# Four expert walks, one-hots a tile ahead, router work before the features, and reordered first loads in a fused attention and expert kernel

### Which function is being tuned?

```python
xn = layernorm(x)                                  # x: 4 x 8192 x 1024, f32
# s: linear attention (16 heads of 64) and a dense layer of hidden size 4096
h = layernorm(xn) * g1 + b1
q, k, v = split(h @ qkv_w.T)
q, k = elu(q) + 1, elu(k) + 1
kv, ksum = einsum('bhnd,bhne->bhde', k, v), k.sum(2)
a = einsum('bhnd,bhde->bhne', q, kv) / (q . ksum + 1e-6)
y = xn + a @ proj_w.T + proj_b
s = y + gelu(layernorm(y, g2, b2) @ fc1_w.T + fc1_b) @ fc2_w.T + fc2_b
# r: 2 shared experts (middle 512) and the top 2 of 16 routed ones (middle 256)
r = shared(xn) + sum_top2(weight * (silu(xn @ wg_e) * (xn @ wu_e)) @ wd_e)
out = x + s * silu(r)
```

### What was edited?

The list of routed tiles is walked in four walks of 22, 22, 14 and 21 tiles, with a weight buffer each; a load waits for the last use of that walk's buffer. The first three weight loads and two token gathers are issued near the end of the second stage. The eight loads of the first dense layer's weights, of 16 KB a partition each, are cut in two and begin at routed tile 8 instead of 4. The three first tiles of x are loaded ahead of the value weights. The casts of the key weights are shared by ScalarE and VectorE, and VectorE centres both halves before the first statistics. The one-hot products of a tile are consumed at the end of the next; the multiplied one-hots move to GpSimd, which makes two per slot, and VectorE makes one. VectorE's router work and one-hots of a tile stand between the tile's keys and its features. Rows of the projected key-value product are spread over six steps instead of four, and GpSimd makes the diagonal of a token group at the start of eight steps. Buffers and banks are renamed to match. The diff is cut to its core.

```diff
@@ -115,8 +115,9 @@
...
 
-UNITS = [("k_mean", 0, 0), ("k_mean", 0, 1), ("k_bias", 0, 0), ("k_bias", 0, 1), ("rw_mean", 0, 0)]
-UNITS += [("k", t, h) for h in range(2) for t in range(4)]
+UNITS = [("k_mean", 0, 0), ("k_bias", 0, 0), ("k_bias", 0, 1), ("k_mean", 0, 1)]
+UNITS += [("k", t, 0) for t in range(4)]
+UNITS += [("k", 0, 1), ("k", 1, 1), ("rw_mean", 0, 0), ("k", 2, 1), ("k", 3, 1)]
 for _t in range(4):
...
@@ -166,8 +167,22 @@
...
 
-WALKS = [0, 27, 53]
-TILE = [WALKS[s % 3] + s // 3 for s in range(RT)]
+
+WALK_LEN = [22, 22, 14, 21]
+WALKS = [sum(WALK_LEN[:b]) for b in range(4)]
+STEPS = [(b, r) for r in range(max(WALK_LEN)) for b in range(4) if r < WALK_LEN[b]]
+TILE = [WALKS[b] + r for b, r in STEPS]
+BUF = [b for b, r in STEPS]
+SHORT_END = STEPS.index((2, WALK_LEN[2] - 1))
+LAST_USE = {}
+for _s, (_b, _r) in enumerate(STEPS):
+    LAST_USE[_s] = STEPS.index((_b, _r - 1)) if _r else None
+
+FC1_AT = {8 + 4 * n: n for n in range(12)}
+FC1_AT.update({SHORT_END + 3 + 4 * n: 12 + n for n in range(4)})
+
+
+KV_ROWS = {6: (0, 3), 7: (3, 6), 8: (6, 9), 9: (9, 12), 10: (12, 14), 11: (14, 16)}
 
...
@@ -262,9 +277,9 @@
...
     rq = Mem(nc, zw, zr).alloc("rq", [128, 80 * 16], F32)
-    Zo = Mem(nc, zw + 6 * KB, zw + 10 * KB)
-    ohl = [Zo.alloc(f"ohl{i}", [128, 128], BF16) for i in range(4)]
-    ohh = [Zo.alloc(f"ohh{i}", [128, 160], BF16) for i in range(4)]
+    Zo = Mem(nc, zw + 6 * KB, zw + 12 * KB)
+    ohl = [Zo.alloc(f"ohl{i}", [128, 256], BF16) for i in range(8)]
+    ohh = [Zo.alloc(f"ohh{i}", [128, 80], BF16) for i in range(8)]
     Za = Mem(nc, zr, ztop)
...
@@ -322,12 +337,13 @@
...
     Zc = Mem(nc, zr, ztop)
-    wrb = [Zc.alloc("wrb0", [128, 6144], BF16)]
+    wrb = [Zc.alloc(f"wrb{i}", [128, 6144], BF16) for i in range(2)]
+    wrb += [Mem(nc, yreg + 48 * KB, yreg + 64 * KB).alloc("wrb2", [128, 6144], BF16)]
+    xg = [Zc.alloc(f"xg{i}", [128, D], BF16) for i in range(4)]
+    wrb += [Zc.alloc("wrb3", [128, 6144], BF16)]
     xgt = [Zc.alloc(f"xgt{i}", [128, D], BF16) for i in range(2)]
-    xg = [Zc.alloc(f"xg{i}", [128, D], BF16) for i in range(4)]
     sr = [Zc.alloc(f"sr{i}", [128, 256], BF16) for i in range(2)]
     mr = [Zc.alloc(f"mr{i}", [128, 256], BF16) for i in range(2)]
-    wrb += [Zc.alloc(f"wrb{i}", [128, 6144], BF16) for i in (1, 2)]
     sgs = [Zc.alloc(f"sgs{i}", [128, 512], BF16) for i in range(2)]
...
@@ -397,14 +413,13 @@
...
 
-        load_x(0)
+        for t in range(3):
+            load_x(t)
         e.dma_start(out=_t3(rwf.ap(), 16), in_=_rows(rw)).then_inc(
             *count("rw_load", "rw_loaded", by=16))
-        load_x(1)
         for k in range(8):
...
                 *count(f"wv_load{k}", "wv_loaded", k, by=16))
-        load_x(2)
         for i, (dst, src) in enumerate([(row, d_row), (identf, d_identf), (trib, d_tri), (blk, d_blk), (iotab, d_iota),
...
@@ -665,12 +683,15 @@
...
                 prepare_q()
-            if IDS_AT <= tile < IDS_AT + 16:
-                for n in range(4 * (tile - IDS_AT), 4 * (tile - IDS_AT) + 4):
+            if IDS_AT < tile < IDS_AT + 17:
+                for n in range(4 * (tile - IDS_AT) - 4, 4 * (tile - IDS_AT)):
                     w.wait_ge("slot_low", n)
                     w.wait_ge("slot_high", n)
-                    t.matmul(pb[7][:, 260:420], ohl[n % 4].ap(), ohh[n % 4].ap(), start=False,
-                             stop=False).then_inc(*count("pe", "ids", n))
+                    for part in range(2):
+                        last = t.matmul(pb[7][:, 260 + 80 * part:340 + 80 * part],
+                                        ohl[n % 8].ap()[:, part * 128:(part + 1) * 128],
+                                        ohh[n % 8].ap(), start=False, stop=False)
+                    last.then_inc(*count("pe", "ids", n))
             if tile in SBC_AT:
...
@@ -758,8 +779,8 @@
...
                 turn_kv()
-            if 6 <= s < 10:
-                for r in range(4 * (s - 6), 4 * (s - 6) + 4):
+            if s in KV_ROWS:
+                for r in range(*KV_ROWS[s]):
                     project_kv(r)
...
@@ -937,19 +958,23 @@
...
         count.marks["replicated",] = ("dve", count.now["dve"])
+        for k in range(1, 8, 2):
+            w.wait_ge("wk_loaded", k)
+            v.tensor_copy(wk.ap()[:, k * D:(k + 1) * D], wf_at("k", k)).then_inc(
+                *count("dve", "wk_cast", k))
 
...
             v.scalar_tensor_tensor(_t3(rwb.ap(), 16),
-                                   pb[4][:, 0:16].unsqueeze(1).broadcast_to((128, 8, 16)),
+                                   pb[PLACE["rw_mean", 0, 0] % 5][:, 0:16].unsqueeze(1).broadcast_to((128, 8, 16)),
                                    -1.0 / D, _t3(rwf.ap(), 16), op0=ALU.mult, op1=ALU.add).then_inc(
...
 
-            weights, bank = (wk, pb[h]) if kind == "k" else (wv, pb[5 + h])
+            weights, bank = (wk, pb[3 * h]) if kind == "k" else (wv, pb[5 + h])
             w.wait_ge("mean", kind, 7, h)
...
@@ -1014,28 +1039,29 @@
...
         centre("k", 0)
-        centre_router()
-        for t in range(3):
-            stats(t)
+        centre("k", 1)
+        stats(0)
         keys(0, 0)
-        centre("k", 1)
+        stats(1)
         features(0, 0)
         norm(0)
+        keys(1, 0)
+        stats(2)
+        features(1, 0)
+        keys(2, 0)
+        norm(1)
+        keys(0, 1)
+        features(2, 0)
+        keys(1, 1)
+        norm(2)
+        features(0, 1)
+        centre_router()
         stats(3)
-        keys(1, 0)
-        keys(2, 0)
-        features(1, 0)
-        norm(1)
-        features(2, 0)
         keys(3, 0)
-        keys(0, 1)
+        features(1, 1)
         features(3, 0)
-        keys(1, 1)
-        features(0, 1)
-        norm(2)
-        features(1, 1)
+        keys(2, 1)
         centre("v", 0)
-        keys(2, 1)
         keys(3, 1)
...
@@ -1117,7 +1143,7 @@
...
                     *count("dve", "weights"))
-            if t == RANK_AT:
+            if t == RANK_AT + 1:
                 w.wait_own()
...
@@ -1210,20 +1236,20 @@
...
             i, high = n // 2, (I1, I2)[n % 2]
-            if n >= 4:
-                w.wait_ge("ids", n - 4)
+            if n >= 8:
+                w.wait_ge("ids", n - 8)
             elif n == 0:
                 w.wait_own()
-            a = ohh[n % 4].ap()
-            h = small(high)[:, i:i + 1]
-            v.tensor_scalar(a[:, 0:80], row.ap()[:, R_J:R_J + 80], h, float(i), op0=ALU.is_equal,
-                            op1=ALU.mult).then_inc(*count("dve"))
-            v.tensor_scalar(a[:, 80:160], row.ap()[:, R_J:R_J + 80], h, c_of(C_PCOL),
-                            op0=ALU.is_equal, op1=ALU.mult).then_inc(*count("dve", "slot_high", n))
+            v.tensor_scalar(ohh[n % 8].ap(), row.ap()[:, R_J:R_J + 80], small(high)[:, i:i + 1], None,
+                            op0=ALU.is_equal).then_inc(*count("dve", "slot_high", n))
 
...
             keys(t, 1)
+            router(t)
+            if IDS_AT <= t < IDS_AT + 16:
+                for n in range(4 * (t - IDS_AT), 4 * (t - IDS_AT) + 4):
+                    slot_high(n)
             if t + 3 < NT:
...
@@ -1232,7 +1258,6 @@
...
                 logits(t)
-            router(t)
             if t == QPREP_AT:
...
@@ -1244,9 +1269,6 @@
...
                                        op1=ALU.subtract).then_inc(*count("dve", "q_centred", k))
-            if IDS_AT <= t < IDS_AT + 16:
-                for n in range(4 * (t - IDS_AT), 4 * (t - IDS_AT) + 4):
-                    slot_high(n)
 
...
@@ -1458,7 +1481,7 @@
...
 
-        for k in range(8):
+        for k in range(0, 8, 2):
             w.wait_ge("wk_loaded", k)
...
@@ -1505,18 +1528,20 @@
...
         key_bias(1)
-        for t in range(3):
-            scales(t)
+        scales(0)
         exp_k(0, 0)
-        scales(3)
-        for t in range(1, 4):
-            exp_k(t, 0)
+        scales(1)
+        exp_k(1, 0)
+        scales(2)
+        exp_k(2, 0)
         exp_k(0, 1)
         exp_k(1, 1)
+        scales(3)
+        exp_k(3, 0)
         value_bias(0)
         exp_k(2, 1)
+        value_bias(1)
         exp_k(3, 1)
-        value_bias(1)
         for t in range(4):
...
@@ -1754,9 +1780,9 @@
...
             g.memset(vb[i].ap(), 1.0).then_inc(*count("pool", "vb_ones", i))
-        w.wait_ge("wk_loaded", 7)
-        load_xt(1)
         for k in range(8):
+            if k == 4:
+                load_xt(1)
             w.wait_ge("wv_loaded", k)
...
@@ -1765,10 +1791,13 @@
...
             i, low = n // 2, (4, 5)[n % 2]
-            if n >= 4:
-                w.wait_ge("ids", n - 4)
-            g.tensor_scalar(ohl[n % 4].ap(), iotab.ap(), rsm.ap()[:, low * 32 + i:low * 32 + i + 1],
-                            None, op0=ALU.is_equal).then_inc(*count("pool", "slot_low", n))
+            if n >= 8:
+                w.wait_ge("ids", n - 8)
+            a = rsm.ap()[:, low * 32 + i:low * 32 + i + 1]
```

(130 more changed lines are left out.)

### What does the profiler show before the change?

The page is one execution under the profiler, slowest core; times in us unless marked ns, Lnnn a source line. Parts: engine busy times, 40 slices in busy tenths (PEclk is TensorE's granted clock), DMA queues, the critical chain, the costliest instruction groups (busy, mean ns, idle before and its releaser), DMA issues.

```text
span 2526.5 us, 33205 instructions; the slowest of 8 cores (2487.4 to 2526.5 us)
## 1 busy us (share of the span) xinstructions
PE 2276.0 (90%) x11317; PEld 1065.8 (42%) x11543; DVE 1057.9 (42%) x1789; ACT 841.7 (33%) x1361; POOL 573.4 (23%) x540
## 2 busy tenths in 40 slices
PE   2899998677889997959799998999999999999998
PEld 1355544333334443424344444444444444444443
DVE  1767779555478871212122222204233140423314
ACT  1243433222378872313233332332221313222130
POOL 2003332222444412213122222202111020211102
PEclk8899999899899998979899999999999999999999
DMA  8385654222439649697746546743223141322312
GB/s 197 87 174 129 138 129 89 62 63 49 72 72 159 134 134 173 153 109 143 172 118 159 128 115 139 149 119 117 67 84 108 45 140 42 117 67 84 109 59 84
DMA packets 188149, 283.41 MB, mean 112 GB/s; under 512 B 88080, under 2 KB 113040, under 8 KB 184784
## 3 DMA queue, kind: packets, MB, share of 16 engines
q0 software_dynamic: 58496, 116.97, 26.6%
q1 hardware_dynamic: 129488, 164.31, 21.8%
HBM read 467.84 MB, written 71.04 MB: 213 GB/s over the span
## 4 chain that ended last, share of the span: by engine, by line
PE 75%; DMA 9%; DVE 6%; issue 3%; SPq 2%; POOL 2%; ACT 1%; DVEq 0%; POOLq 0%; ACTq 0%
PE pb L894 18%; PE pb L912 17%; PE pb L564 13%; DMA wrb<-wr,widx 7%; PE pb L792 6%; PE pb L841 5%; PE pb L748 4%; PE pb L806 4%; PE pb L704 4%; PE pb L860 2%; DVE bst L968 1%; POOL ohl L1770 1%; PE pb L829 1%; DVE kp L993 1%; DVE fk L1002 1%
## 5 line engine op out<-in xcount | busy, mean ns | idle before, releaser
L894 PE MATMUL pb<-h2t,fc 128*128 128x512 bf16 x2008 | 443.8, 381 | 6.1 <-DVE h2t L1414 3.8
L912 PE MATMUL pb<-fc,ge 128*128 128x512 bf16 x2006 | 441.0, 379 | 2.2
L894 PEld LDWEIGHTS pb<-h2t,fc 128*128 128x128 bf16 x2048 | 201.0, 98 | 247.7 <-issue 7.9
L912 PEld LDWEIGHTS pb<-fc,ge 128*128 128x128 bf16 x2048 | 200.4, 98 | 241.6
L1691 ACT ACTIVATE ge<-pb,f1c 128x512 bf16<-128x512 f32 x256 | 175.9, 687 | 295.6 <-PE pb L894 295.6
L564 PE MATMUL pb<-wk,xt 128*128 128x512 bf16 x993 | 248.6, 402 | 25.9 <-DVE wk L957 22.8
L564 PE MATMUL pb<-wv,xt 128*128 128x512 bf16 x998 | 231.8, 381 | 4.0 <-DVE wv L957 2.3
L841 PE MATMUL pb<-wrb,xgt 128*128 128x512 bf16 x612 | 162.0, 405 | 76.2 <-DMA wrb<-wr,widx 75.2
L1434 DVE SCALAR_TENSOR_TENSOR th<-th,acc 128x1024 f32<-128x1024 f32 x32 | 39.1, 1223 | 381.3 <-ACT th L1702 381.3
L1911 POOL TENSOR_TENSOR tt<-tt,y1d 128x1024 f32<-128x1024 f32 x32 | 67.8, 2118 | 525.5 <-DVE tt L1440 525.5
L1858 POOL DMA_INDIRECT wrb<-wr,widx x79 | 78.4, 992 | 476.5 <-PE pb L829 475.9
(11 more groups left out here) (191 smaller groups left out, 2837.1 us busy)
## 6 DMA issues: line engine op xcount, KB each, us to landing
xb<-x SPq DMA_DIRECT2D x64, 512.0 KB, 4.4
xt<-xT POOLq DMA_DIRECT2D x24, 1024.0 KB, 13.1
yr_d<-yr SPq DMA_DIRECT2D x79, 256.0 KB, 2.2
xo<-x SPq DMA_DIRECT2D x32, 512.0 KB, 3.5
out<-xo SPq DMA_DIRECT2D x32, 512.0 KB, 2.6
xn_d<-xn SPq DMA_DIRECT2D x32, 256.0 KB, 2.6
y_d<-y SPq DMA_DIRECT2D x32, 256.0 KB, 4.2
h_d<-h SPq DMA_DIRECT2D x32, 256.0 KB, 3.3
```

The costliest lines, as they stand in the source:

```text
L894: last = t.matmul(pb[m % 4][:, :], fc1.ap()[:, c * HID + o * 128:c * HID + o * 128 + 128], h2t.ap()[:, c * 512:(c + 1) * 512], start=c == ...
L912: last = t.matmul(pb[4 + 2 * (i % 2) + h][:, :], ge.ap()[:, k * 512 + q * 128:k * 512 + q * 128 + 128], fc2.ap()[:, k * D + h * 512:k * D ...
```

### How fast was the old version?

| what | value |
|---|---|
| time, median of 3 runs | 2582.69 us (2524.02 to 2710.48) |
| profiled execution | 2528.1 us |
| its span, slowest core (core 6) | 2526.5 us |
| spans of the 8 cores | 2487.4 to 2526.5 us |
| mean granted clock of the cores | 0.963 to 0.971 |
| TensorE busy | 2276.0 us (90%) |
| VectorE busy | 1057.9 us (42%) |
| ScalarE busy | 841.7 us (33%) |
| GpSimd busy | 573.4 us (23%) |
| software queue | 116.97 MB, 26.6% of 16 engines |
| hardware queue | 164.31 MB, 21.8% of 16 engines |

### What was expected?

TensorE, busy 90% of the span, sets the time, so only its idle time can be won. 20 + 48 + 45 + 5 - 3 = 115 us off the profiled 2526.5 us gave 2415 us, range 2375 to 2475.

### Did it help?

Faster: a run takes 3.5% less time than it did.

The changed kernel's median is 2446.11 us (2432.70 to 2519.51 in 4 runs), against 2558.60 us for the kernel before in 4 runs (2524.02 to 2710.48). The ratio is 0.9654, with a 95% interval of 0.9556 to 0.9751: the kernel is 3.5% faster. Every ratio here leaves out the runs in which the cores of one die showed a lower clock, or which took over 1.5% longer than the fastest of their kernel, while the medians take in all runs. The profiled execution took 2441.35 us.

A forecast was written before the change was run, and what follows sets the result against it.

The forecast's parts named there:

- the five terms: Parts of the forecast gain: first loads 20, one-hots 48, expert weights 45, spread rows 5, router work minus 3 us.
- One-hots: Tile stage: made a tile ahead in eight buffers, TensorE's 31.7 and 23.7 us waits are hidden; net 48 us.
- First loads: Start: x loads ahead and both key halves centred first remove most of TensorE's 22.8 us wait; about 20 us.
- Router work ahead of the features: VectorE's tile loop: fills its wait for exponentials but holds features back, mostly covered by two products' slack; costs 0 to 5 us.
- Spread rows of the projected product: Projected key-value product: spreading its rows returns some 5 of 8.6 us of TensorE's waits.
- Expert weights: Routed stage: loads four steps ahead, early first fetches and halved, later dense loads win 45 of 75.2 us gather waits.
- the prefetch "before the stage begins": Before the routed stage: the first three expert weight loads are fetched early, part of the 45 us gain.
- The strongest feared way to a slower kernel: Tiles: router operations and one-hots ahead of features starve accumulation some 3 us in 27 tiles (80 us); 2545 us results.
- Its other half: Routed stage: early gathers only move the waits for weights, which with the starved features gives 2545 us.

### Why was the prediction right, and where its terms were not?

The forecast was 2415 us with a range of 2375 to 2475 us, and clearly faster. The kernel came to 2446.11 us in the median, 31 us above the point. The forecast took 115 us off the profiled span of 2526.5 us; the slowest core's span fell by 87 us, to 2439.8 us, and the median core's by 96.6 us. Direction and range held; four of the five terms had the wrong size, their errors partly cancelled, and it is in part luck that the time came out in the range.

**Main cause.** The gain comes from consuming the one-hot rows a tile later out of eight buffers. With only that in the kernel before, the ratio was 0.9621 (0.9565 to 0.9678), against 0.9654 (0.9556 to 0.9751) for the whole change. That one part shortened the stretch from the first logits product to the first query product from 570.8 to 494.6 us. All other parts together took 17 us more off the median core (2420.4 to 2403.2 us). What they do to the time, which the slowest core sets, is open: the two ratios don't differ beyond their intervals, while the medians of all runs are 2478.78 us with the one part and 2446.11 us with the whole change.

**One-hots, forecast at 48 us net, measured at 56.5 us: a near sum of two wrong sizes.** The forecast counted TensorE's 55 us of waits less 4 us for more narrow products, which makes 51 us and not 48, and called one-hots made a tile ahead hidden. It missed that the products behind each wait were slower too. Before the change the key products, which come right after the waits, took 439 to 444 ns each on seven cores and 479 ns on core 5, and the value products behind them 379 ns. The granted clock of these tiles was 0.90 to 0.92 on the seven cores and 0.86 on core 5, between the 1.2 and 2.4 GHz levels (0.5 and 1.00); without the waits it was 0.99 to 1.00 in the same work, and the key products took 379 to 385 ns. That raises this part's worth to 76 us. The Trainium skill, page "TensorE: Matmul & The Clock Gate", section "What's actually happening", says that "the default state is throttled, and activity releases the throttle"; the trace agrees, with 0.86 to 0.92 where TensorE stood still in every tile and 0.99 to 1.00 where it did not.

It also missed the cost of moving the multiplied one-hots to GpSimd. The forecast took 0.64 us for each from the old instruction and concluded that 5 us a tile would fit. They took 0.76 and 0.82 us, 6.3 us a tile, on an engine that also issues loads and waits for each tile's features, and TensorE waited 11.9 us for them. With VectorE making two and GpSimd one as before, all else changed, the stretch took 496.6 us instead of 514.3 us and the kernel 2425.9 us, with a ratio of 0.9592 (0.9517 to 0.9666). The narrow products, put at 4 us, cost 2.6 us.

**First loads, forecast at 20 us, measured at 15.7 us.** The reading was right: TensorE's 22.8 us wait for the keys' second half came from x tile 2, queued behind the value weights, and it fell to waits of a few us. The gain was still there at the product that ranks the tokens (372.4 us, against 388.5 us where only the one-hots were moved), and then was given back to the one-hots' new division: both kernels started their queries at 594.8 us on core 5, and with the old division in the changed kernel they started at 580.2 us.

**Router work ahead of the features, forecast at a cost of 0 to 5 us: right.** With it put back behind the features, the stretch took 510.6 us instead of 514.3 us.

**Spread rows of the projected product, forecast at 5 us: missed.** The waits for the rows fell from 8.6 to 2.4 us, and a wait of 7.0 us for a diagonal, which GpSimd now makes earlier, went too. But the wait for the turned key-value tile ahead of the rows grew from 0.6 to 10.1 us on most cores, and the query stage went only from 267.8 to 266.3 us; on core 4, where that wait was 1.0 us, it took 263.0 us. What makes it longer was not tested.

**Expert weights, forecast at 45 us, measured at 50.6 - 27.8 = 23 us.** The waits for weights did go, and by elimination because of the four walks with a buffer each: with the dense layer's loads timed as before they stayed at 6 to 18 us, and with the first gathers put back at 10 to 32 us, against 38 to 75 us before the change. The failed step is the prefetch "before the stage begins", counted as free. The early gathers made the last store of y take 26.5 us to land instead of the median's 4.1 us (the six stores of y between 840 and 900 us took 24.4 us in the median, and 2.6 us with the gathers put back); the first shared activation waits for that store, and TensorE stood for 32.5 us. With these gathers put back, the hand-over took 17.1 us instead of 48.0 us, the routed stage 622.7 us instead of 591.2 us, and the kernel 2444.05 us: the wait only changes its place.

**What the slowest core adds.** The forecast subtracted from the slowest core's span as if all cores moved alike. The routed stage's weight gathers share the DMA engines with transposing loads, whose issue took 71.6 us for a group of four on core 7, against 5.9 us with no gathers after the first four. TensorE waited 55.4 us behind them. In the run without those gathers, which is faster by what it leaves out, the spans lay within 17 us of each other and the routed stage took 573.5 us on all cores, against 587.6 to 636.4 us. The change does not touch this stall, which was there before: one group took 45.5 us on core 6, and TensorE waited 26.2 us for an expert weight load meanwhile, which is part of the 75.2 us that the forecast counted from. With only the one-hots moved, one group took 87.8 us on core 7. Why it is long on one core and short on another stays open. The Trainium skill, page "DMA: Bandwidth & Descriptors", section "Issuing engines are not separate DMA queues", says that transfers started by different engines run on the same 16 DMA engines and interleave; the trace agrees, as GpSimd's gathers stretched the sync engine's stores and transposes.

The strongest feared way to a slower kernel, features starved for 3 us in each of 27 tiles, did not happen: waits for features came to 7.7 us in all on the slowest core. Its other half, that early gathers only move the waits, was true.

### What carries over to other kernels?

Where an in-order engine consumes a small helper result at the end of the step that makes it, move the consumption one step later and double the buffers before rebalancing the work between engines: here that alone brought the kernel to 0.9621 of its time, and the rebalancing cost 18 us of the stretch. Price such a wait with the slower products behind it, not by its idle time alone. A prefetch is free only if nothing that it crowds is waited for, so look up what the next stage waits on, stores that guard a reused buffer included; and compare stage by stage over all cores before subtracting from the slowest one.

### What did the runs show of the hardware that was not expected?

- Taking away 55 us of waits saved 76 us on the median core; the key products behind them had taken 439 to 444 ns on seven cores and 479 ns on one, instead of 379 to 385 ns.
- A GpSimd comparison of 128 by 128 elements took 0.60 us with one operation, and 0.76 or 0.82 us with a multiplication added; in the same stretches, the product of 160 columns took 0.23 us and each of 80 columns 0.20 us, so halving the columns shortened a product by 0.03 us only. All of them together kept TensorE busy for 7.0 us uncut and 9.6 us cut in two.
- A group of four transposing loads held the sync engine's queue for 5.9 us without weight gathers and for up to 71.6 us with them in the changed kernel (87.8 us with only the one-hots moved), and not alike on all cores: for the group at some 1010 us, cores 1 and 4 showed 37 to 46 us in the changed kernel, with the router work put back, with the first gathers put back and with the old division of the one-hots.
